# All rotated queries of layer 1 summed on DVE, and the steps of every stage in another order

## The diff under test

The keys' two sums stay on Pool. In the strings, only the places of `hi` and `lo`, of a few steps and the counts of WARM differ (in BODY a letter is a step: q QUERIES, t QTURN, s SCORES, n SCALE, r QROPE, w PTURN, v PV, o WO):

```diff
--- before.py
+++ after.py
@@ -37,7 +37,7 @@
 
 CENTRED = {("a", 1): ["table"], ("f", 1): ["gate", "same"], ("f", 2): ["gate"], ("f", 3): ["tanh", "gated"]}
 POSITIONS = 512
-SUMMED_BY_DVE = (0,)
+SUMMED_BY_DVE = (0, 1, 2, 3, 4, 5, 6, 7)
 HD = (128, 128, 96)
 GROUPS = (8, 8, 4)
 KV = (4, 8, 4)
@@ -284,33 +284,31 @@
 
 
 
-START = """hi LN:a0 TURN:a0 hi lo lo SPREAD:a0 TURN:ctx GATES hi SPREAD:ctx hi hi lo"""
-HEAD = ("""hi QUERIES:0:0 lo hi lo VALUES:0:0 lo hi VALUES:0:1 hi lo hi hi lo hi lo KEYS:0:0 lo lo lo KEYS:0:1
+START = """LN:a0 TURN:a0 hi GATES hi lo SPREAD:a0 lo TURN:ctx hi SPREAD:ctx hi lo hi"""
+HEAD = ("""lo hi QUERIES:0:0 VALUES:0:0 hi hi lo lo hi VALUES:0:1 lo hi lo KEYS:0:0 hi hi lo lo lo lo KEYS:0:1
     QTURN:0:0 hi""",
-        """BLANK lo QUERIES:1:0 hi QUERIES:1:1 hi QROPE:0 lo QROPE:1 QTURN:1:0 hi lo""",
-        """lo SPREAD:a2 hi lo lo QUERIES:2:0 VALUES:2:0 VALUES:2:1 hi lo hi lo hi lo hi KEYS:2:0 KEYS:2:1 lo QTURN:2:0
-    hi hi""")
-BODY = ("""hi lo q lo w s o t n v hi x hi lo lo hi""",
-        """q w hi s lo n r o lo lo hi hi t v hi lo""",
-        """lo lo q w hi s lo o n t v hi""")
-TAIL = ("""QUERIES:0:7 hi lo hi ROPE PTURN:0:5 SCORES:0:6 WO:0:4 hi lo SCALE:0:6 QTURN:0:7 PV:0:5 hi hi PTURN:0:6 lo
-    SCORES:0:7 lo lo WO:0:5 SCALE:0:7 hi lo hi PV:0:6 KEYS:1:0 lo lo PTURN:0:7 WO:0:6 hi lo hi lo hi PV:0:7 hi
-    lo VALUES:1:0 WO:0:7 hi""",
-        """PTURN:1:5 SCORES:1:6 QTURN:1:7 WO:1:4 hi lo SCALE:1:6 PV:1:5 SCORES:1:7 PTURN:1:6 hi SCALE:1:7 lo WO:1:5
-    PV:1:6 PTURN:1:7 hi hi lo PV:1:7 lo lo WO:1:6 hi lo WO:1:7 hi hi""",
-        """lo QUERIES:2:3 hi SCORES:2:2 PTURN:2:1 QTURN:2:3 WO:2:0 lo hi hi SCALE:2:2 lo hi PV:2:1 PTURN:2:2 SCORES:2:3
-    lo lo SCALE:2:3 PV:2:2 WO:2:1 hi PTURN:2:3 lo hi lo WO:2:2 PV:2:3 hi lo WO:2:3 hi lo hi hi""")
+        """BLANK QUERIES:1:0 lo lo hi hi QROPE:0 lo QROPE:1 QUERIES:1:1 hi QTURN:1:0""",
+        """lo SPREAD:a2 QUERIES:2:0 VALUES:2:0 VALUES:2:1 hi hi hi lo lo lo hi lo KEYS:2:0 KEYS:2:1 hi hi QTURN:2:0 lo""")
+BODY = ("""lo hi q lo w s o t n v hi hi hi hi x lo lo""",
+        """hi lo q w s lo n o r t hi lo v lo hi hi""",
+        """lo q w hi s lo n o t v hi""")
+TAIL = ("""lo QUERIES:0:7 hi ROPE PTURN:0:5 SCORES:0:6 WO:0:4 lo hi hi SCALE:0:6 QTURN:0:7 lo PV:0:5 PTURN:0:6 hi
+    SCORES:0:7 SCALE:0:7 WO:0:5 lo hi lo lo lo hi PV:0:6 lo KEYS:1:0 hi lo PTURN:0:7 hi WO:0:6 lo PV:0:7 hi hi
+    lo lo VALUES:1:0 WO:0:7 hi""",
+        """PTURN:1:5 SCORES:1:6 QTURN:1:7 WO:1:4 lo lo SCALE:1:6 hi PV:1:5 hi SCORES:1:7 PTURN:1:6 lo hi WO:1:5
+    SCALE:1:7 PV:1:6 lo lo PTURN:1:7 hi PV:1:7 lo WO:1:6 hi WO:1:7 lo hi hi""",
+        """lo QUERIES:2:3 hi SCORES:2:2 PTURN:2:1 QTURN:2:3 WO:2:0 lo hi SCALE:2:2 lo hi PV:2:1 PTURN:2:2 hi SCORES:2:3
+    lo lo SCALE:2:3 PV:2:2 WO:2:1 hi lo hi PTURN:2:3 lo WO:2:2 PV:2:3 hi lo WO:2:3 hi hi lo hi""")
 BESIDE = """- - MASK HOT - -"""
-FEED0 = """lo lo OUT:0 LN:f0 hi VALUES:1:1 lo hi hi KEYS:1:1 hi hi WARM:p:9:0 hi QUANT0 lo hi QTURN0:0 KROPE:0 lo
-    QTURN0:1 lo GATE0 QUANT0I hi hi WARM:p:12:1 KROPE:1 KTURN:0 QTURN0:2 lo DOWN0 KTURN:1 LN:a1 TURN:a1 hi hi lo
-    lo"""
-FEED1 = """OUT:1 LN:f1 WARM:v:11:3 TURN:f1 hi lo MEAN1 lo LORA1 hi hi ROUTE1 SCORE1 COEF1 BASE1 HTURN1 lo BASE1LO hi hi
-    lo UP1 WARM:v:15:4 ADD1 LN:a2 TURN:a2 lo lo lo hi"""
-FEED2 = """CONTEXT3 OUT:2 LN:f2 BIAS2 TURN:f2 ROUTE2 hi BASE2 HTURN2 hi lo BASE2LO ADD2 WARM:v:16:5"""
-MIX = """hi LN:a3 lo hi FORWARD3 lo WARM:v:4:6 hi hi INVERSE3 WARM:v:28:7 lo LAGS3 WTURN3 lo lo MIX3 lo lo RESULT3
-    WARM:v:7:8"""
-FEED3 = """LN:f3 TURN:f3 GATE3:0 hi hi lo GATE3:1 hi hi lo lo GATE3:2 lo HTURN3:0 hi hi lo GATE3:3 hi hi lo lo HTURN3:1
-    lo GATE3:4 HTURN3:2 hi GATE3:5 HTURN3:3 hi DOWN3:0 lo lo HTURN3:4 DOWN3:1 HTURN3:5 ADD3 DOWN3:2"""
+FEED0 = """lo OUT:0 LN:f0 VALUES:1:1 hi KEYS:1:1 hi hi hi lo WARM:p:11:0 QUANT0 lo QTURN0:0 lo QTURN0:1 KROPE:0 lo
+    GATE0 QUANT0I WARM:p:15:1 hi hi KTURN:0 QTURN0:2 hi hi KROPE:1 lo hi DOWN0 KTURN:1 hi LN:a1 TURN:a1 lo hi"""
+FEED1 = """OUT:1 LN:f1 lo WARM:v:11:3 TURN:f1 lo MEAN1 LORA1 hi lo ROUTE1 SCORE1 COEF1 hi hi lo BASE1 hi HTURN1 BASE1LO
+    lo lo hi UP1 hi ADD1 WARM:v:14:4 hi LN:a2 hi lo TURN:a2 lo lo"""
+FEED2 = """OUT:2 CONTEXT3 BIAS2 LN:f2 TURN:f2 lo ROUTE2 BASE2 lo HTURN2 BASE2LO ADD2 WARM:v:15:5"""
+MIX = """hi hi LN:a3 lo hi hi FORWARD3 hi WARM:v:7:6 hi INVERSE3 lo lo LAGS3 WARM:v:28:7 lo lo lo WTURN3 MIX3 RESULT3
+    WARM:v:5:8"""
+FEED3 = """LN:f3 TURN:f3 GATE3:0 hi lo GATE3:1 hi lo GATE3:2 HTURN3:0 hi hi hi hi lo lo lo lo GATE3:3 HTURN3:1 hi
+    GATE3:4 hi lo lo hi hi HTURN3:2 GATE3:5 lo HTURN3:3 lo DOWN3:0 HTURN3:4 DOWN3:1 HTURN3:5 ADD3 DOWN3:2"""
 
 
 def step_of(word):
```

## What the kernel has to compute

```python
q = (query @ Wq).reshape(nb, q_len, H, D).transpose(0, 2, 1, 3)      # H = 32, D = 128
k = (key @ Wk).reshape(nb, q_len, KVH, D).transpose(0, 2, 1, 3)
v = (value @ Wv).reshape(nb, q_len, KVH, D).transpose(0, 2, 1, 3)
q = q * cos + _rotate_half(q) * sin
k = k * cos + _rotate_half(k) * sin
...
scores = jnp.einsum('bhqd,bhkd->bhqk', q, k) / jnp.sqrt(jnp.float32(D))
scores = jnp.where(mask == 0, jnp.float32(-1000000000.0), scores)
attn = jax.nn.softmax(scores, axis=-1)
x = jnp.einsum('bhqk,bhkd->bhqd', attn, v)
return x.transpose(0, 2, 1, 3).reshape(nb, q_len, H * D) @ Wo
```

## Baseline

| | |
|---|---|
| median of 3 runs | 338.24 us (337.98 to 349.66) |
| the profiled execution's own time | 337.75 us |
| its span on the slowest core | 335.8 us (cores 333.6 to 335.8) |
| PE busy | 298.2 us, 89% |
| DVE busy | 261.7 us, 78% |
| ACT busy | 202.6 us, 60% |
| POOL busy | 44.4 us, 13% |
| mean granted TensorE clock, by core | 0.984 to 0.990 |

### Its profile

The page is one execution under the profiler, slowest core; times in us unless marked ns, Lnnn a source line. Parts: engine busy times, 40 slices in busy tenths (PEclk is TensorE's granted clock), DMA queues, the critical chain, the costliest instruction groups (busy, mean ns, idle before and its releaser), DMA issues.

```text
span 335.8 us, 4662 instructions; the slowest of 8 cores (333.6 to 335.8 us)
## 1 busy us (share of the span) xinstructions
PE 298.2 (89%) x1606; PEld 245.7 (73%) x1606; DVE 261.7 (78%) x448; ACT 202.6 (60%) x408; POOL 44.4 (13%) x38
## 2 busy tenths in 40 slices
PE   1499999999999768998999988989989988888995
PEld 0488888878788656877888767779887657846783
DVE  3578658977898899899999679567786477986892
ACT  1787678689966345675978573436787454301760
POOL 0000120011302121333533010000023110000000
PEclk9999999999999786999999999999999999999999
DMA  7999999987499424669976525337766630600000
GB/s 185 325 349 317 348 337 343 343 286 270 165 302 325 155 100 166 244 227 286 339 260 221 187 96 187 126 128 218 235 238 216 209 125 0 221 1 0 3 0 31
DMA packets 11111, 68.10 MB, mean 203 GB/s; under 512 B 1360, under 2 KB 1744, under 8 KB 4048
## 3 DMA queue, kind: packets, MB, share of 16 engines
q1 hardware_dynamic: 11088, 67.81, 60.5%
HBM read 67.54 MB, written 0.26 MB: 202 GB/s over the span
## 4 chain that ended last, share of the span: by engine, by line
PE 47%; DVE 27%; ACT 14%; issue 7%; DMA 3%; POOL 2%; SPq 0%; ACTq 0%; DVEq 0%; POOLq 0%
PE bank_q L592 16%; PE bank_o L592 11%; DVE split L1148 10%; ACT prob L1026 6%; PE bank_s L592 5%; ACT split L957 3%; DMA raw<-in_weights 3%; DVE bias L1270 2%; PE bank_v L741 2%; PE bank_s L720 2%; POOL prob L1509 1%; PE bank_p L729 1%; DVE rotary L1231 1%; ACT OT L957 1%; DVE OT L1286 1%
## 5 line engine op out<-in xcount | busy, mean ns | idle before, releaser
L1148 DVE TENSOR_TENSOR split<-raw,split 128x1024 fp32r<-128x1024 f32 (+3 forms) x130 | 151.7, 1200 | 12.4 <-ACT split L957 12.0
L957 ACT ACTIVATE split<-raw 128x1024 fp32r<-128x1024 f32 (+3 forms) x130 | 124.1, 1001 | 23.4 <-DMA raw<-in_weights 10.0
L592 PE MATMUL bank_q<-split,zT 128*128 128x512 f32 (+2 forms) x312 | 79.7, 406 | 4.0 <-ACT zT L957 2.0
L592 PEld LDWEIGHTS bank_q<-split,zT 128*128 128x128 f32 x312 | 58.9, 197 | 17.4 <-ACT zT L957 3.1
L592 PE MATMUL bank_o<-split,OT 128*128 128x512 f32 (+1 forms) x240 | 61.1, 403 | 1.7 <-DVE OT L1286 0.9
L592 PEld LDWEIGHTS bank_o<-split,OT 128*128 128x128 f32 (+1 forms) x240 | 43.9, 189 | 11.9 <-DVE OT L1286 1.3
L1509 POOL TENSOR_TENSOR prob<-prob,sinv 128x512 f32<-128x512 f32 (+1 forms) x20 | 19.2, 960 | 175.6 <-DVE sinv L1279 175.6
L1026 ACT ACTIVATE prob<-bank_s,bias 128x128 f32<-128x128 f32 (+1 forms) x80 | 26.7, 346 | 23.9 <-DVE bias L1270 23.8
L1493 POOL TENSOR_TENSOR qn<-rotary 128x512 f32<-128x512 f32 x9 | 18.6, 2067 | 27.3 <-DVE rotary L1233 25.9
L741 PE MATMUL bank_v<-PT,V 128*128 128x256 f32 (+1 forms) x80 | 20.7, 381 | 1.0 <-ACT PT L957 0.7
L1286 DVE TENSOR_TENSOR OT<-bank_v,OT 128x512 fp32r<-128x512 f32 (+1 forms) x20 | 13.8, 688 | 9.5 <-ACT OT L957 9.5
(11 more groups left out here) (195 smaller groups left out, 351.3 us busy)
## 6 DMA issues: line engine op xcount, KB each, us to landing
raw<-in_weights SPq DMA_DIRECT2D x54, 1024.0 KB, 8.2
raw<-in_weights SPq DMA_DIRECT2D x7, 768.0 KB, 5.3
inv<-in_ffn SPq DMA_DIRECT2D x1, 1152.0 KB, 23.1
four<-in_fourier SPq DMA_DIRECT2D x1, 896.0 KB, 10.5
rope_sb<-in_rope SPq DMA_DIRECT2D x1, 512.0 KB, 20.6
raw<-in_weights SPq DMA_DIRECT2D x1, 512.0 KB, 4.3
raw<-in_weights SPq DMA_DIRECT2D x1, 384.0 KB, 3.2
route_sb<-in_route SPq DMA_DIRECT2D x1, 324.0 KB, 9.6
```

The lines of the kernel that those rows point to most:

```text
L592: mm = pe.matmul(out, lhs[i][a], rhs[i][b], start=first and i == a == b == 0, stop=last and i == len(lhs) - 1 and (a, b) == passes[2][:2])
L957: act.activation(dst, src, ACT.Copy, **scaled).then_inc(act_done, one(step, event))
L1148: dve.tensor_tensor(w[:, 1, half(i, h)], raw[i % RAW_SLOTS][:, half(i, h)], f(w[:, 0, half(i, h)]), ALU.subtract).then_inc(dve_done, one(s ...
```

## On the chip

Faster: a run takes 0.68% less time than it did.

| | before | after |
|---|---|---|
| median | 337.98 us (5 runs) | 335.43 us (5 runs, 335.04 to 336.62) |
| ratio | | 0.9932, 95% interval 0.9913 to 0.9951 |
| span of the profiled execution, by core | 333.6 to 335.8 us | 331.3 to 334.8 us |

The kernel is 0.7% faster, about 2.3 us by the ratio. One of the five runs before, at 349.66 us, was in a slower state that shows in some executions whatever the kernel, and all ratios here are of fast runs alone. These are lines of the page after: busy time, busy share by slice, and the shares of the engines in the chain that ended last.

What follows compares the result with a forecast made beforehand. TensorE and DVE together were taken to bound the kernel in the middle of layer 1's attention. 338.2 - 1.5 (DVE part) - 0.5 (order) = 336.2 us, between 331.5 and 340.

Steps and rivals of the forecast that it cites:

- PE and DVE bound the kernel together in the middle of layer 1: Layer 1's attention, 145 to 195 us: PE busy 47.3 of 50 us and DVE 44.5, at full clock.
- The sum on Pool costs a split 1.04 us, the sum on DVE 0.69 us, so DVE's loop gets 0.35 us a group shorter: Layer 1's attention: moving 7 query sums from Pool to DVE shortens DVE by 2.5 us in all.
- The total of seven times 1.04 = 7.3 us: DVE work removed in layer 1's attention if all 7 Pool sums delayed a split; 4.8 us of sums added.
- this term: The DVE part, from moving layer 1's query sums off Pool: -1.5 us of kernel time.
- PE idles only 2.7 of 50 us, so not all of it reaches the end: Layer 1's attention: a shorter DVE gives back one or two microseconds, then PE is the limit.
- The order adds or removes no real work, its one place with much to win is the stretch at granted clock 0.85, and it gives about -0.5 us: New step order, whole kernel: about -0.5 us, in either direction by two or three.
- the stretch at granted clock 0.85: From 115 to 145 us: 4.5 us of TensorE's work lost; full clock there given one chance in four.

## Review

### Why the prediction was right, and which of its terms was not

**The cause of the gain.** Before, a weight split on DVE that started while Pool summed the rotated queries waited for Pool's end: two splits took 3.46 us, where two in a row take 2.35 in the kernel after. Behind them on DVE stood the subtraction that makes the low part of `OT`, and TensorE's output product waited for it: 0.88 us within the 9.5 us from group 2 to group 3. Both halves of the change act on this one wait. The sum on DVE takes it away in full, for 0.69 us of DVE a group; the new order takes away about half, as the `OT` subtraction, which reads PSUM and is not kept back, now fills part of the time of Pool's sum. With the seven sums moved alone the kernel was 1.8 us faster (ratio 0.9948), with the order alone 2.5 us (0.9925), with both 2.3 us (0.9932): on top of the order, moving the sums gave nothing that could be measured. With one split moved behind the `OT` subtraction in the old order and nothing else it was 1.25 us faster (0.9963), half of what the order gives; where the other half comes from is left open below. With an addition on Pool, read by nobody, beside each of the seven DVE sums it took 342.5 us, 7.1 more than the changed kernel.

The Trainium skill, page "SBUF — State Buffer", section "Who interferes with whom", says that a DVE instruction with two SBUF inputs contends with a GpSimd instruction that reads SBUF, calls the port pair that the two engines share an exclusive lock, and says that a DVE instruction with at most one SBUF input, outside the 2-port modes, does not contend. The traces agree in all three: a split that began beside Pool's addition ends 1.09 us after Pool's end, cutting that addition in four brings the split from 2.33 to 1.48 us, and the `OT` subtraction takes 0.69 us beside Pool's sum and 0.68 us without it.

**PE and DVE bound the kernel together in the middle of layer 1.** Held. PE does a full group in 8.35 us, and in every kernel tried whose DVE loop was shorter than that, the distances between the score matmuls of groups 3 and 4 and of groups 4 and 5 were 8.35 to 8.37 us, whether the rotary products were 7.65 or 7.88 us apart; with Pool's unread additions and 9.0 us apart layer 1's attention grew by 6.8 us.

**The sum on Pool costs a split 1.04 us, the sum on DVE 0.69 us, so DVE's loop gets 0.35 us a group shorter.** Held for the full loop: 8.26 to 7.88 us. The wait itself is a little longer than was worked out, 1.1 us, as two splits in a row take 2.35 us and not twice 1.21. The total of seven times 1.04 = 7.3 us did not hold. From 128 to 198 us (core 4) the splits took 44.9 us before and 39.4 us with only the sums moved, 33 splits each time: 5.5 us. Five of the seven Pool sums kept a split back by 1.1 us (core 0); the other two by 0 and 0.14 us, as no split came up while they ran, or only near their end. Less the 4.8 us of sums, DVE got 0.7 us shorter in work where 2.5 was forecast. The time fell by 1.8 us all the same, against 1.5 forecast for this term, 1.25 of it in layer 1's attention. So a sum that came out far too large stood behind a term that came out about right. Where the time came back can be seen in one place: the wait sat just ahead of what TensorE waits for, and TensorE's wait for `OT` fell from 0.88 to 0.51 us.

**PE idles only 2.7 of 50 us, so not all of it reaches the end.** Held, and it goes with the two halves not adding up: 1.8 and 2.5 would make 4.3 us, and 2.3 came. With the order alone and with both halves, the three distances from group 2 to group 5 are TensorE's own 8.35 to 8.37 us, so a shorter wait on DVE buys nothing there.

**The order adds or removes no real work, its one place with much to win is the stretch at granted clock 0.85, and it gives about -0.5 us.** This step was wrong. The slowest core still shows 0.85 there, and the order alone gives 2.5 us, nearly all in layer 1's attention (75.7 us for 78.2). Half of it is shown to come from where one split stands beside Pool's sum. What is left for the order once the sums are on DVE is indeed about 0.5 us (0.9948 to 0.9932), and what is left for the sums once the order is there is nothing measurable. So the total, 336.2 us forecast and 335.4 measured, came out near in part by luck: of two terms that overlap, one was taken at its full size and the other, for a wrong reason, at about what the overlap leaves of it. The timeline of the kernel before had what was missed: on core 0 the two long splits run from 150.48 to 153.93 us, Pool's sum to 152.85, and the `OT` subtraction, which need not wait for Pool, stands behind them. That stretch was read for its cost, and not for what else DVE could do meanwhile.

**Left open.** Layer 0's feed-forward takes 21.2 us for 21.7, but its cores lie between 20.5 and 22.0 us in one and the same execution, so no part of the gain is put down to its new order. The other half of what the order gives is not traced to single words: with the order alone the distance from group 0 to group 1 is 4.68 us and with both halves 4.55, for 5.34 before, 5.34 with the sums alone and 5.34 with the one split moved, so this part has to do with the order and not with that split. Which words shorten it, and which lengthen the next distance (6.70 to 7.01), was not tried alone.

### What to carry to other kernels

- When Pool and DVE work on SBUF at the same time, price the pair: a weight split with two SBUF inputs waited for the end of the Pool addition that ran, and the profile shows this as a longer operation (2.3 us for 1.2), not as idle time. Two remedies made this kernel faster: the Pool work done on DVE, where it took 0.69 us for the 2.14 recorded on Pool, or a DVE operation that reads PSUM put beside it. A third, the Pool instruction cut into four, brought the loss from 1.1 to about 0.6 us a group; it was tried on additions that nobody waits for.
- Before two remedies are added up, ask whether they remove the same wait, and how far off the next engine's own pace is. Here each alone gave 1.8 and 2.5 us, and both 2.3.
- Measure progress by landmarks (group to group), not by busy shares of a fixed window: in 50 us the shares barely moved, while the groups moved by 2.7 us.

### What the runs showed of the hardware

- About half of the 2.14 us recorded for Pool's sum is waiting, by this estimate: with one split moved and the sum on Pool, a DVE split that was running when the sum began ended at 166.09 us and Pool at 167.23; with Pool's unread addition beside the DVE sum, the DVE sum ended at 167.72 and Pool at 168.88. Pool's own share of a 128 x 512 fp32 addition is thus about 1.14 to 1.16 us, by either pair. The record is shorter where less of the DVE operation was left (1.80 us for 2.13). So the wait goes both ways, and both records hide it in the duration.
- Cut into four, the same Pool addition spans 4.20 us. It takes turns with the splits, and is over later; DVE waits less (1.48 us for a split in place of 2.33).
- Although nobody reads its result, a Pool addition of 128 x 512 beside each of seven groups made the changed kernel 7.1 us slower, about 1 us for each.
